# State-space heads on one core: the carried part is scaled into the local part's PSUM bank before the local products are added to it

**Profile.** One profiled execution on the slowest core, in us unless ns is written; L12 is line 12 of the kernel. 1 busy time (PEld: TensorE's weight loads), 2 busy tenths in 40 slices (PEclk: granted clock), 3 DMA queues, 4 the chain that ended last, 5 costly groups with the idle time before them and its releaser, 6 DMA issues.

```text
span 2556.5 us, 34018 instructions
## 1 busy us (share of the span) xinstructions
PE 2282.6 (89%) x10567; PEld 1688.2 (66%) x10568; DVE 1874.8 (73%) x2875; ACT 944.6 (37%) x1956; POOL 683.2 (27%) x545
## 2 busy tenths in 40 slices
PE   0789989989897899899878999999999988999998
PEld 0344444444455678778666888888888876788886
DVE  8989898889896765676545668768777785666665
ACT  3243342342432232342343444444434444322222
POOL 5434434343341443335331012122212210000000
PEclk9999999999998899999988999999999998999999
DMA  5000001010023432343241000010010101000001
GB/s 207 17 34 33 33 17 50 17 41 25 33 83 130 144 115 82 114 149 114 101 158 34 1 33 17 17 38 21 17 38 21 49 17 50 25 25 25 25 12 66
DMA packets 50502, 142.19 MB, mean 56 GB/s; under 512 B 4768, under 2 KB 4768, under 8 KB 46064
## 3 DMA queue, kind: packets, MB, share of 16 engines
q1 hardware_dynamic: 31872, 89.89, 10.0%
q10 hardware_dynamic: 12864, 32.81, 3.5%
q0 software_dynamic: 5680, 18.62, 2.4%
HBM read 106.95 MB, written 34.34 MB: 55 GB/s over the span
## 4 chain that ended last, share of the span: by engine, by line
PE 42%; issue 30%; POOL 10%; DVE 8%; POOLq 6%; ACT 3%; ACTq 0%; DMA 0%; DVEq 0%; another core or an unknown queue 0%
PE bank L341 9%; PE bank L343 9%; PE bank L342 9%; PE bank L2351 3%; PE bank L2352 3%; PE bank L2350 3%; PE bank L2304 3%; POOLq L494 2%; POOL g_v L495 2%; POOL g_v L502 2%; POOLq L520 1%; POOLq L517 1%; POOLq L506 1%; PE bank L2414 1%; POOL g_eu L501 1%
## 5 line engine op out<-in xcount | busy, mean ns | idle before, releaser
L2179 PE MATMUL bank<-um,w_in 128*128 128x512 f32 x576 | 263.5, 612 | 5.5 <-DVE lm L1515 5.3
L2179 PEld LDWEIGHTS bank<-um,w_in 128*128 128x128 f32 x576 | 110.0, 196 | 136.7 <-issue 128.5
L341 PE MATMUL bank<-u_hi,aw_hi 128*128 (+1 forms) x384 | 158.6, 413 | 12.9 <-DVE u_lo L1920 9.1
L1135 ACT ACTIVATE probs<-bank,nmx 128x128 f32<-128x128 f32 (+3 forms) x256 | 131.8, 528 | 91.6 <-DVE nmx L1943 91.6
L1142 ACT ACTIVATE pt_hi<-bank 128x512 fp32r<-128x512 f32 (+1 forms) x192 | 94.0, 526 | 165.0 <-PE bank L2304 163.8
L343 PE MATMUL bank<-u_hi,aw_lo 128*128 (+1 forms) x384 | 152.1, 396 | 0.0
L342 PE MATMUL bank<-u_lo,aw_hi 128*128 (+1 forms) x384 | 151.9, 396 | 0.0
L1958 DVE TENSOR_TENSOR pt_lo<-bank,pt_hi 128x512 fp32r<-128x512 f32 (+1 forms) x192 | 108.7, 593 | 42.5 <-ACT pt_hi L1142 41.1
L341 PE MATMUL bank<-u_hi,fw_hi 128*128 128x512 f32 x352 | 136.9, 389 | 0.0
L342 PE MATMUL bank<-u_lo,fw_hi 128*128 128x512 f32 x352 | 136.9, 389 | 0.0
L343 PE MATMUL bank<-u_hi,fw_lo 128*128 128x512 f32 x352 | 136.9, 389 | 0.0
(11 more groups left out here) (388 smaller groups left out, 6202.3 us busy)
## 6 DMA issues: line engine op xcount, KB each, us to landing
m_stage<-in_moe SPq DMA_DIRECT2D x21, 1024.0 KB, 5.3
y_slot<-m_o ACTq DMA_DIRECT2D x39, 256.0 KB, 2.7
g_v<-in_fT SPq DMA_DIRECT2D x18, 512.0 KB, 3.3
gates<-g_v SPq DMA_DIRECT2D x18, 512.0 KB, 2.8
f_stage<-in_ffn SPq DMA_DIRECT2D x11, 768.0 KB, 4.3
u_g<-gates SPq DMA_DIRECT2D x8, 1024.0 KB, 10.7
aw_in<-in_att SPq DMA_DIRECT2D x4, 1280.0 KB
w_in<-in_w_in ACTq DMA_DIRECT2D x1, 4640.0 KB, 16.8
```

The lines of the kernel that those rows point to most:

```text
L341: nc.tensor.matmul(out, hi_w, hi_x, start=start, stop=False)
L1135: A(probs[:, h % 2, PR_AT[qb]:PR_AT[qb] + w], S_[bk][:, c0:c0 + w], ACT.Exp, bias=nmx[:, h % 2, qb:qb + 1], scale=SCALE, accum_out=rsum[:, ...
L2179: mm = M(dst[:], w_in[:, k, c0:c0 + P], um[:, k, :], start=(k == 0), stop=(k == KC - 1))
```

**Old kernel.**

| | before |
|---|---|
| median of 3 runs | 2552.84 us (2552.5 to 2559.88) |
| profiled execution: its own time, its span | 2558.35 us, 2556.5 us |
| TensorE busy | 2282.6 us, 89% of the span |
| VectorE busy | 1874.8 us, 73% |
| ScalarE busy | 944.6 us, 37% |
| GpSimd busy | 683.2 us, 27% |
| stretch 355 to 422 us (67 us): busy TensorE, VectorE, ScalarE | 61.89, 59.79, 28.86 us |
| granted TensorE clock in that stretch | 0.97 |

**Task.**

```python
dA_cs = jnp.cumsum(dA, axis=-1)
seg = dA_cs[..., :, None] - dA_cs[..., None, :]
Lmat = jnp.where(tri, jnp.exp(seg), 0.0)
xdt = xc * dtc[..., None]
CB = jnp.einsum('bclgn,bcsgn->bcgls', Cc, Bc)
Y_diag = jnp.einsum('bcgls,bgHcls,bcsgHp->bclgHp', CB, Lmat, xdt)              # local part
...
Y_off = jnp.einsum('bclgn,bcgHpn,bgHcl->bclgHp', Cc, prev, jnp.exp(dA_cs))      # carried part
y = (Y_diag + Y_off).reshape(b, l, NHEADS, HEADDIM) + x * D_skip[None, None, :, None]
y = y.reshape(b, l, D_INNER)
y = y * jax.nn.silu(z)
```

**Patch.** YO is now first multiplied by `e2` into YD (`carried`), over the full 512 tokens; for the first block, which carries nothing, TensorE puts into YO a product with a column of zeros. The skip and local products then accumulate on what VectorE wrote (`start=False`). The carried products of pair j+1 are issued behind the local ones of pair j. What is left behind the local products is one multiplication by `zs`. In VectorE's stream the order of a round becomes: gate product of pair j, carried product of pair j+1, masks of pair j+2, then the piece of the other stage; before, it was masks of j+1, the four operations of pair j, then the piece. Ahead of the loop, both the carried product of pair 0 and the masks of pair 1 now stand before `inverse(second)`.

```diff
@@ ScalarE
                     if j >= 2:
-                        act.wait_ge(y_done, PAIRS * b + j - 1)
+                        act.wait_ge(yd_filled, PAIRS * b + j - 1)
                     A(e2[:, j % 2, :], EB[:], ACT.Exp).then_inc(l_done, 1)
@@ VectorE
+                def carried(j):
+
+                    dve.wait_ge(yo_done, PAIRS * b + j + 1)
+                    dve.wait_ge(l_done, 9 * (PAIRS * b + j + 1))
+                    V.tensor_tensor(YD[:], YO[:], e2[:, j % 2, :], ALU.mult).then_inc(yd_filled, 1)
+
                 masked(0)
+                carried(0)
+                masked(1)
                 inverse(second)
                 third, fourth = mamba_pair(b, 2), mamba_pair(b, 3)
                 for j in range(PAIRS):
+                    dve.wait_ge(yy_done, PAIRS * b + j + 1)
+                    dve.wait_ge(zs_done, PAIRS * b + j + 1)
+                    V.tensor_tensor(xa[:, j, :], YD[:], zs[:, j, :], ALU.mult).then_inc(y_done, 1)
                     if j < PAIRS - 1:
-                        masked(j + 1)
-                    dve.wait_ge(yy_done, PAIRS * b + j + 1)
-                    dve.wait_ge(l_done, 9 * (PAIRS * b + j + 1))
-                    xj, ej = xa[:, j, :], e2[:, j % 2, :]
-                    step.inc(V.tensor_tensor(ej[:, P:T], YO[:, P:T], ej[:, P:T], ALU.mult))
-                    dve.wait_ge(zs_done, PAIRS * b + j + 1)
-                    step.inc(V.tensor_tensor(xj[:, 0:P], YD[:, 0:P], zs[:, j, 0:P], ALU.mult))
-                    step.wait()
-                    V.tensor_tensor(xj[:, P:T], YD[:, P:T], ej[:, P:T], ALU.add).then_inc(y_read, 1)
-                    dve.wait_ge(y_read, PAIRS * b + j + 1)
-                    V.tensor_tensor(xj[:, P:T], xj[:, P:T], zs[:, j, P:T], ALU.mult).then_inc(y_done, 1)
+                        dve.wait_ge(y_done, PAIRS * b + j + 1)
+                        carried(j + 1)
+                    if j < PAIRS - 2:
+                        masked(j + 2)
 
                     if j == 0:
                         clamp(third, 0)
@@ TensorE
+                def carry(j):
+
+                    M(YO[:, 0:P], ident_b[:], neg4[:, 0, P - 1:P].to_broadcast([P, P]), start=True, stop=True)
+                    for tb in range(1, TB):
+                        mm = M(YO[:, tb * P:(tb + 1) * P], state[:, tb - 1, j * P:(j + 1) * P], cT[:, tb * P:(tb + 1) * P],
+                               start=True, stop=True)
+                    mm.then_inc(yo_done, 1)
+
+                carry(0)
                 for j in range(PAIRS):
-                    if j:
-                        pe.wait_ge(y_read, PAIRS * b + j)
-                    M(YD[:], d_diag[:, j, :], xa[:, j, :], start=True, stop=False)
+                    pe.wait_ge(yd_filled, PAIRS * b + j + 1)
+                    M(YD[:], d_diag[:, j, :], xa[:, j, :], start=False, stop=False, skip_group_check=True)
                     pe.wait_ge(m_ready, 2 * (PAIRS * b + j + 1))
                     for tb in range(TB):
                         for hh in range(2):
-                            M(YD[hh * HD:(hh + 1) * HD, tb * P:(tb + 1) * P], xdt[:, tb, (2 * j + hh) * HD:(2 * j + hh + 1) * HD],
-                              lm[:, j % 2, hh, tb * P:(tb + 1) * P], start=False, stop=(tb == TB - 1))
-                    for tb in range(1, TB):
-                        mm = M(YO[:, tb * P:(tb + 1) * P], state[:, tb - 1, j * P:(j + 1) * P], cT[:, tb * P:(tb + 1) * P],
-                               start=True, stop=True)
+                            mm = M(YD[hh * HD:(hh + 1) * HD, tb * P:(tb + 1) * P], xdt[:, tb, (2 * j + hh) * HD:(2 * j + hh + 1) * HD],
+                                   lm[:, j % 2, hh, tb * P:(tb + 1) * P], start=False, stop=(tb == TB - 1), skip_group_check=True)
                     mm.then_inc(yy_done, 1)
+                    if j < PAIRS - 1:
+                        carry(j + 1)
                     if j < PAIRS - 2:
                         sums(j + 2)
```

More of the change, by code:

```diff
@@ L277, in network @@
         s_done, state_done = sem("s_done"), sem("state_done")
-        z_done, zs_done, y_read = sem("z_done"), sem("zs_done"), sem("y_read")
+        z_done, zs_done = sem("z_done"), sem("zs_done")
+        yo_done, yd_filled = sem("yo_done"), sem("yd_filled")
         r_done, l_done, m_ready, yy_done, y_done = sem("r_done"), sem("l_done"), sem("m_ready"), sem("yy_done"), sem("y_done")
@@ L371, in network @@
         N_MASKS = 10 + 5 + 4
-        DVE_MAMBA = 67
+        DVE_MAMBA = 51
         SETUP_STEPS = 23
```

**Predicted.** VectorE was taken to set the head loop's pace; its 17 us saving was lost to stalls on late exponentials, and a projection 2 us later in each of four sequences added 8 us: 2561 us, range 2545 to 2572.

**Outcome.** Change in run time: +0.73%.

| | before | after |
|---|---|---|
| median of 6 runs each | 2554.61 us (2552.5 to 2559.88) | 2572.9 us (2570.25 to 2578.98) |
| ratio, 95% interval | 1 | 1.0073 (1.0058 to 1.0088) |
| profiled execution: its own time, its span | 2558.35 us, 2556.5 us | 2575.54 us, 2573.7 us |

A forecast was written before the change was run, and what follows sets the result against it.

The forecast's parts named there:

- The rival: Follow-ups' rival, head loop: the accumulation itself costs; with both moves put back, 2562 us or more; no chance given.
- its price for the new order: VectorE's order ahead of and in the head loop: output projection 2 us later a sequence, +8 us in four.
- the delay ahead of the loop: Ahead of the head loop: inverse waits 1.9 us for pair 0's carried product and pair 1's masks, delaying ScalarE's gate.
- the chain that the masks wait for in the loop: Head loop: from the carried product through skip, local and exponent products to the last exponential, 6.4 us.
- VectorE sets the pace, and two products for four operations save about 0.5 us a pair: Head loop, VectorE: about 1.3 us for 1.84 a pair, 17 us in 32 pairs if it stayed gapless.
- The masks, set ahead of the scan piece, will wait up to 1.6 us in every second round: Head loop, VectorE: about 4.8 us of work against a 6.4 us wait, so stalls up to 1.6 us.
- A round then costs 5.6 us, what it costs before: Head loop: a round costs about (6.4 + 4.8)/2 = 5.6 us instead of 4.8, so the gain is gone.
- The inverse comes 1.9 us later: Ahead of the head loop, VectorE: inverse waits 1.9 us for pair 0's carried product and pair 1's masks.
- The last carried product comes 3 us later, and the projection 2 us, 8 us in all: End of head loop: 3 us later than YD's release, 0.9 us no longer behind it; four sequences +8 us.
- The way named for a faster kernel: Head loop: masks seldom late as scan pieces differ in length; half of 17 us survives, 2544 us; faster by over 0.3%: 0.18.

**Why the direction was right and the size was not.**

The main cause of the loss is the new order on VectorE, not the accumulation. Two things moved in it: the masks (VectorE's products of C·B with the exponentials) of pair j+2 came to stand ahead of the scan piece of round j, and the carried product of pair 0 and the masks of pair 1 ahead of the inverse. With the order put back at both places, the accumulation made the kernel 0.4% faster than the kernel before (2550.22 us beside 2558.93, ratio 0.996). The old arithmetic in the new order was 1.0% slower (2587.13 us, ratio 1.0103). The changed kernel, measured on another chip against the kernel before there, had 1.0073. By these ratios the order costs 1.0 to 1.1% with either arithmetic, and the accumulation brings 0.3 to 0.4% in either order. The rival, that accumulating on what VectorE wrote costs more than it saves, through the earlier wait on that bank or TensorE's added product with zeros, falls.

The step of the prediction that failed is its price for the new order: 2 us a sequence, 8 us in all. The output projection, counted from the sequence's first masks, came 5.7, 4.8, 4.3 and 5.7 us later in the four sequences, and the kernel took 18 us longer. Two terms of that price were too small: the delay ahead of the loop, and the chain that the masks wait for in the loop.

Point by point, in the second sequence:

- "VectorE sets the pace, and two products for four operations save about 0.5 us a pair": right within the loop. Busy time of VectorE fell by 21.5 us in all. With the order put back, the two products took 371.78 - 370.37 = 1.41 us (1.3 forecast, 1.84 before), and pairs 2 to 7 took 42.71 - 17.32 = 25.4 us between their skip products, where the kernel before took 41.92 - 14.62 = 27.3.
- "The masks, set ahead of the scan piece, will wait up to 1.6 us in every second round, since products, exponents and exponentials take 6.4 us after the bank is handed over": right as a mechanism. In the changed kernel the carried product of pair 4 ended at 381.78 + 0.70 = 382.48 us and the last exponential of pair 6 at 386.74 + 2.14 = 388.88, which is 6.4 us, and the masks waited 1.22 us. This place alone was worth the most: with only the masks put back behind the scan piece the kernel took 2558.68 us, a ratio of 1.0 where the changed kernel had 1.0073.
- "A round then costs 5.6 us, what it costs before": too small. From pair 2 to pair 7 the changed kernel took 47.37 - 18.62 = 28.8 us, 5.75 us a round, and the kernel before 27.3, which is 5.46. The forecast took the 6.4 us of one pair for every round. Two pairs earlier the same chain ran from 368.41 + 0.70 = 369.11 us, the end of pair 2's carried product, to 375.36 + 2.14 = 377.50, the last exponential of pair 4: 8.4 us, and the masks waited 2.02 us. TensorE did pair 2's skip and local products in 2.08 + 1.97 us, pair 3's in 1.02 + 1.09. The granted clock was 0.50 from 369 to 373 us, which is the lower level of 1.2 GHz, after TensorE had waited 2.49 and 2.46 us with one product of 0.50 us between; from 376 us on it was 1.00. The change did not bring this slow stretch: in the kernel before, the chain from the release of the bank for pair 2 (358.93 + 0.56 = 359.49 us) to the last exponential of pair 4 (365.30 + 2.15 = 367.45) took 8.0 us, with a granted clock of 0.52 from 361 to 364 us, and the masks of pair 4, asked for behind the scan piece, did not wait. The page "TensorE: Matmul & The Clock Gate" of the Trainium skill (section "What's actually happening") gives the array two states, half the clock when idle and the full clock when busy; the 0.50 and 1.00 of this trace agree with the two levels.
- "The inverse comes 1.9 us later": this term was mis-sized most. It came 4.46 - 1.20 = 3.3 us later. The two operations set ahead of it have waits of their own (0.68 us for `e2`, 0.59 us for the exponentials of pair 1), which the sum left out. ScalarE's gate, which waits for GpSimd's work behind the inverse, followed by 3.1 us, and so did the masks of pair 2. There, in addition, the clamp (the piece of the other stage's work in round 0) no longer ran inside VectorE's wait for those masks, which went from 1.64 to 5.95 us, but behind them; so pair 2's products began 4.0 us late, not 3.1.
- "The last carried product comes 3 us later, and the projection 2 us, 8 us in all": the last carried product ended 5.4 us later than the last release of the bank did before (47.31 us for 41.87, counted from the first masks). The carried products that no longer lie behind it gave back 0.7 us (0.9 forecast), so the projection started 4.8 us later. Both placements were named, and each was priced too low.
- The way named for a faster kernel, that the masks would seldom be late, did not come: they were late in four of six rounds of the second sequence (5.95, 2.02, 1.22, 0.27 us).

One thing stays open: what the 8.7 us gained with both orders put back consist of. In the second sequence the projection starts no earlier than before, counted from its first masks (45.75 us for 45.63): what the loop gains, the late start of pair 0 takes. The two profiled executions differ by only 4.5 us in span. The fourth sequence's masks start 5.1 us earlier (681.56 us for 686.69), and 3.5 us of that come between the third sequence's masks and the fourth's (167.36 us for 170.90), where TensorE was granted a higher clock: 0.99 from the third projection to the fourth sequence's masks, and 0.96 in the kernel before. So this trace doesn't show the loop's saving reaching the end, and it is the medians that show the 0.4%. In the new order it can be followed: in the second sequence the old arithmetic starts the projection at 52.24 us and the accumulation at 50.41. An order with only the carried product of pair 0 ahead of the inverse, and the masks of pair 1 behind it, was not tried.

**What to carry to other kernels.**

When a change shortens an operation and also moves the work around it in an in-order stream, price the two apart; here the arithmetic brought 0.4% and the order took 1.1%. Work that waits for another engine belongs behind work that is ready: for each moved operation, count the time from the event that starts its inputs' chain, and add the waits of the operations themselves to the delay of everything behind them. And take a chain's length from every round: here it was 6.4 us in one round and 8.0 in another of the same kernel, where TensorE ran at the low clock.

**What the runs showed of the hardware.**

- After two waits of 2.49 and 2.46 us, with one product of 0.50 us between them, TensorE was granted the low clock, and a short chain took nearly twice as long: 4.05 us for pair 2's skip and local products beside 2.11 us for pair 3's. The view by stretches of the changed kernel (us, busy time of TensorE, its weight loads, VectorE, ScalarE and GpSimd with the number of instructions, then the granted clock, the DMA share and GB/s):

```profile
369.00:373.00 4.00, 3.84 (x18) 2.07 (x18) 3.63 (x5) 0.91 (x2) 1.29 (x2) 0.50 0.13 50
...
376.00:382.00 6.00, 4.93 (x33) 2.79 (x31) 4.34 (x6) 4.42 (x16) 1.72 (x2) 1.00 0.00 0
```

  The kernel before had the low clock at two places of the same loop, with its local products of pairs 0 and 2 (1.96 and 1.97 us). With both orders put back it had it at pair 0 alone. The timeline of TensorE in that kernel, after a wait of 2.97 us for the carried product:

```profile
348.80 2.07 PE L2289 MATMUL bank<-xa,d_diag 128*128 128x512 f32 x2 [2.97 <-DVE bank L1609]
350.80 1.98 PE L2293 MATMUL bank<-lm,xdt 128*64 128x128 f32 x16
```

- The clamp's two operations took 0.48 and 0.42 us in the changed kernel, where GpSimd was idle, and about 1.5 us each where they ran beside GpSimd's products. VectorE and then GpSimd with only the masks put back:

```profile
354.71 1.55 DVE L441 TENSOR_SCALAR g_s<-g_s,inflow 128x512 f32<-128x512 f32 x1
356.18 1.49 DVE L442 TENSOR_SCALAR g_eu<-g_eu 128x512 f32<-128x512 f32 x1
```

```profile
354.70 1.28 POOL L517 TENSOR_TENSOR g_s<-g_s 128x512 f32<-128x512 f32 x1
356.12 1.27 POOL L519 TENSOR_TENSOR g_v<-g_v,g_s 128x512 f32<-128x512 f32 x1
```

  The page "SBUF — State Buffer" of the Trainium skill (section "SBUF: two separate sides") tells of a pair of ports for which some operations of VectorE and those of GpSimd take an exclusive lock, and the one that comes second stands still until the other has ended. The rows agree: each clamp operation starts with one of GpSimd's and ends about 0.3 us after it. So moving the clamp into the wait fills about 3 us of it and saves only the 0.9 us that it needs when alone.
